# Weights of eight routed experts behind an attention stage: four parked in every other unit, three loaded raw and split in place, blank rows written earlier

## The chip, the cores and the metric

One Trainium2 chip, and one of its cores. The metric is the device time of one execution in microseconds (us). Three executions of the kernel before were timed, and one more was taken with the hardware profiler.

## The reference

A layer in two halves. The first is a cross attention with 16 heads of 16 columns, from 4 batches of 512 queries to 1024 context rows; the second is a mixture of experts: every token goes through one shared expert and through the two most probable of eight routed ones. Everything is float32.

```python
x = x + tanh(g_xattn[0]) * xattn(layernorm(x), ctx, ctx, Wq, bq, Wk, bk, Wv, bv, Wo, bo)
z = layernorm(x)                                  # 4 x 512 x 256
shared = swiglu(z @ sw1 + sb1) @ sw2 + sb2        # one shared expert, 256 -> 512 -> 256
probs = softmax(z @ gate_w + gate_b)              # eight routed experts
cw = probs where the expert is in the top 2, else 0
routed = sum over e of cw[e] * (swiglu(z @ rw1[e] + rb1[e]) @ rw2[e] + rb2[e])
x = x + tanh(g_ffn[0]) * (shared + routed)
```

## The kernel before

Every matmul with float32 operands that must be exact is done on a high and a low part of each operand, so each expert's weights (a raw tile of 128 partitions x 1536 float32, 768 KB) are needed as two tiles, 1536 KB together.

The program is written out by hand for each engine, with semaphores. It has three stages.

- **Projections** (to about 112 us): queries, keys and values of all four batches are written to DRAM in parts.
- **Attention** (about 112 to 525 us): 16 units, numbered n = 0 to 15, each of 4 heads of one batch; units 12 to 15 are the last batch. A unit works in eight steps of 128 keys: PE makes scores two steps ahead (psS, line 1508), ACT takes their exponentials, PE multiplies them with the values (psO, line 1535). Beside that PE makes the score tiles whose row maxima the next unit needs (psM, line 1490) and DVE reduces them (line 1142). In step 3 of unit n, ACT copies the turned maxima and POOL splits them in three parts (`split_max`, lines 582 to 596) and stores them by three small DMAs into the last rows of `kq`, the tile of that unit's queries and keys. PE waits for these rows before the first score of unit n + 1, which stands in step 6 of unit n (line 1548). In the last batch the router's work for the first three batches stands between the steps of units 14 and 15; it begins with `r_attn(b)` (line 1582), which waits for `a_in`, the attention output of batch b that SP loads from DRAM (`load_output`, line 482).
- **Experts** (from about 525 us): router of the last batch, shared expert, POOL's scatter of the rows to their experts' regions (`scatter`, line 735), then 39 tiles of 128 rows, of which SP loads each (`load_tile`, line 537), PE multiplies (lines 1741 to 1778), ACT scales and POOL adds to the result by an indirect DMA (line 783).

Two engines issue the DMAs that matter here, each on one queue, in its program's order: SP (q1 in the profile) and POOL (q0).

In each of units 0 to 11 SP loads queries, keys and values of the same unit of the next batch, 12 + 1 DMAs (`load_unit`, `load_values`, lines 402 and 412), as soon as the unit's last values are done. This is called the bulk below: 1664 KB.

The weights take this way. Two experts are split straight into SBUF in units 0 and 1 (`prepare`, line 680). The other seven (`LATE`) are **parked**: in each of units 2 to 8, behind `split_max`, POOL takes a raw tile, subtracts its last row (`less_last_row`, line 668), splits it, stores both parts to DRAM (`w_parts`, lines 701 and 702) and issues the load of the next raw tile and of its last row, spread to all partitions (`raw_in`, line 706). From unit 13 on SP loads the parts back into their final place in SBUF (`late_weights`, line 450): four of these places are the four slots of `kq`, free one by one as the last batch's scores are done; the other three overlap tiles of the attention stage and are loaded at its end. PE's first expert tile waits for all seven (line 1795).

Tiles that may hold fewer than 128 rows read blank rows. POOL makes them behind the second of its four scatters (lines 753 to 760), a 1024 KB store to `acc` included; SP stores them to `zs` (lines 511 to 514) behind its last weight load.

```python
            def late_weights(e, nth):
                if nth:
                    sp.wait_ge(wl_ld, 16 * nth)
                sp.dma_start(wall[:, w_at(e):w_at(e) + WU]..., w_parts[e]).then_inc(wl_ld, 16)
```

## Time and profile before

| what | us |
|---|---|
| three executions, median (lowest to highest) | 701.99 (698.2 to 708.78) |
| the profiled execution | 705.23 |
| its span, first to last instruction | 703.4 |
| PE busy in the span | 631.0 (90%) |
| DVE, ACT, POOL busy | 482.6, 424.4, 280.8 |
| chain that ended last: on PE | 66% of the span |
| chain that ended last: on the max rows' DMA, kq<-msb | 6.1% of the span |

Times inside the profile are counted from the span's start. A line of the timeline gives the start, the duration, engine, source line, operation, tiles (out<-in), shapes and count, and in brackets how long the engine idled before it and what ended that. The busy share of the DMA engines in a window is a mean over 16 engines; "GB/s" gives 40 equal slices of the window. A landing is counted from issue to completion. Names drop digits: `b_sh` is the tile `b2_sh`.

### The profile page before, as it was taken

The page shows a single profiled execution, that of the slowest core. Times are in us where ns is not written, and L with a number is a line of the kernel's source. Part 1 is how long each engine was busy: PE and PEld are TensorE (multiplying, and loading weights), DVE is VectorE, ACT ScalarE, POOL GpSimd, SP SyncE. Part 2 cuts the span into 40 slices and gives each one's busy share as a digit, 9 for nine tenths or more (in the row PEclk, how much of TensorE's full clock was granted, in tenths as well). Part 3 has the DMA queues.
Part 4 walks back from the last instruction along what each step waited for, and adds up shares of the span by engine and source line. Part 5 has one row for each costly group of instructions (what it writes and reads, how often), then busy time and mean ns, then how long its engine had stood idle before and what let it go on. Part 6 is the DMA issues. An engine that isn't in the chain of part 4 may idle for free.

```text
span 703.4 us, 12642 instructions
## 1 busy us (share of the span) xinstructions
PE 631.0 (90%) x3577; PEld 325.2 (46%) x3577; DVE 482.6 (69%) x804; ACT 424.4 (60%) x842; POOL 280.8 (40%) x318
## 2 busy tenths in 40 slices
PE   4996767999999989889899999999988989999990
PEld 3774632333323323223233333335447778888870
DVE  4787876888878768677688888884866774444430
ACT  4775343777777767667577777776752424555540
POOL 2443242424844553543521033113017742656552
PEclk9999996999999999999999999999998999999995
DMA  7999879675587678687587437105038776666645
GB/s 237 356 262 359 187 261 178 92 106 113 127 205 212 158 139 208 142 158 197 121 131 105 63 63 135 71 2 209 33 114 306 258 238 137 99 108 97 95 50 142
DMA packets 83607, 110.29 MB, mean 157 GB/s; under 512 B 16798, under 2 KB 64841, under 8 KB 82604
## 3 DMA queue, kind: packets, MB, share of 16 engines
q1 hardware_dynamic: 70268, 78.34, 47.8%
q0 software_dynamic: 13296, 31.42, 18.0%
q8 instruction: 22, 0.36, 0.2%
q14 instruction: 21, 0.17, 0.1%
HBM read 64.19 MB, written 47.34 MB: 159 GB/s over the span
## 4 chain that ended last, share of the span: by engine, by line
PE 66%; issue 11%; DMA 8%; POOL 6%; DVE 5%; ACT 1%; POOLq 1%; SPq 0%; ACTq 0%; DVEq 0%
PE psO L1535 15%; PE psS L1508 15%; PE psM L1490 13%; PE psH L1752 7%; DMA kq<-msb 6%; PE psY L1778 3%; POOL parts L603 3%; PE psH L1709 2%; PE psX L1603 1%; PE psX L1741 1%; PE psH L1763 1%; DMA acc<-ysb,ids 1%; PE psO L1578 1%; POOL kq L596 1%; PE psM L1508 1%
## 5 line engine op out<-in xcount | busy, mean ns | idle before, releaser
L1142 DVE TENSOR_REDUCE mneg<-psM 128x1 f32<-128x1024 f32 x240 | 282.7, 1219 | 80.8 <-PE psM L1490 80.7
L876 ACT ACTIVATE pr<-psS 128x512 f32<-128x512 f32 x488 | 266.7, 595 | 115.1 <-PE psS L1508 115.0
L1508 PE MATMUL psS<-kq 99*128 99x512 bf16 x488 | 154.7, 391 | 15.1 <-DMA kq<-msb 14.5
L1535 PE MATMUL psO<-pr,vt 128*32 128x512 f32 x1024 | 137.8, 610 | 0.0
L1490 PE MATMUL psM<-kq 96*128 96x512 bf16 x480 | 131.0, 395 | 4.4 <-DVE mneg L1142 2.6
L1508 PEld LDWEIGHTS psS<-kq 99*128 99x128 bf16 x488 | 40.4, 98 | 164.5 <-ACT pr L876 129.6
L585 POOL TENSOR_TENSOR msb<-mcp,none 16x128 bf16<-16x128 f32 x16 | 6.2, 389 | 202.6 <-ACT mcp L853 202.6
L783 POOL DMA_INDIRECT acc<-ysb,ids x39 | 60.2, 1543 | 59.7 <-ACT ysb L999 42.7
L1490 PEld LDWEIGHTS psM<-kq 96*128 96x128 bf16 x480 | 47.4, 100 | 65.5 <-DVE mneg L1142 8.1
L1752 PE MATMUL psH<-wall,zgT 128*128 x234 | 60.9, 396 | 1.4 <-DVE zgT L1373 1.4
L1379 DVE TENSOR_TENSOR rg<-psH,rs 128x256 f32<-128x256 f32 x39 | 16.6, 424 | 57.2 <-ACT rs L987 57.2
L603 POOL TENSOR_TENSOR parts<-kf,parts 128x512 bf16<-128x512 f32 x24 | 30.7, 1297 | 53.4 <-ACT parts L824 53.4
L1752 PEld LDWEIGHTS psH<-wall,zgT 128*128 128x128 f32 x234 | 41.1, 188 | 8.4 <-issue 1.6
L1535 PEld LDWEIGHTS psO<-pr,vt 128*32 128x32 f32 x1024 | 20.1, 108 | 36.6 <-issue 34.9
L1778 PE MATMUL psY<-wall,gT 128*128 x234 | 37.0, 294 | 0.0
L741 POOL DMA_INDIRECT zs<-zx,slot_u x32 | 32.3, 1009 | 11.3 <-issue 10.4
L987 ACT ACTIVATE rs<-psH 128x256 f32<-128x256 f32 x39 | 15.0, 384 | 33.8 <-PE psH L1752 33.8
L1778 PEld LDWEIGHTS psY<-wall,gT 128*128 128x128 f32 x234 | 30.2, 189 | 0.6
L999 ACT ACTIVATE ysb<-psY,zg 128x256 f32<-128x256 f32 x39 | 18.5, 475 | 17.3 <-PE psY L1778 17.3
L596 POOL DMA_DIRECT2D kq<-msb x48 | 23.9, 502 | 4.7 <-POOL msb L591 4.7
L1709 PE MATMUL psH<-zT,wall 128*128 128x512 f32 x96 | 25.5, 421 | 0.0
L1448 PE MATMUL psV<-wAH,tH 128*128 128x256 f32 x64 | 16.0, 336 | 10.5 <-DVE tL L1060 10.5
(250 smaller groups left out, 844.4 us busy)
## 6 DMA issues: line engine op xcount, KB each, us to landing
kq<-k_parts SPq DMA_DIRECT2D x96, 128.0 KB, 7.2
wall<-w_parts SPq DMA_DIRECT2D x7, 1536.0 KB, 7.0
w_parts<-wraw POOLq DMA_DIRECT2D x11, 768.0 KB, 5.0
v_pad<-vst SPq DMA_DIRECT2D x16, 512.0 KB, 9.0
vt<-v_pad SPq DMA_DIRECT2D x16, 512.0 KB, 9.5
k_parts<-parts SPq DMA_DIRECT2D x16, 384.0 KB, 7.4
kq<-q_parts SPq DMA_DIRECT2D x96, 64.0 KB, 6.4
zg<-zs SPq DMA_DIRECT2D x39, 136.0 KB, 2.4
```

Of the source, the lines that this page charges most:

```text
L596: nc.gpsimd.dma_start(qst[SROWS + s:SROWS + s + 1, u], msb[:, parity, s, :]).then_inc(m_ld[u], 16)
L603: nc.gpsimd.tensor_tensor(parts[:, c, m, 2], kf[:, m], parts[:, c, m, 1], ALU.subtract).then_inc(k_ok, 1)
L741: nc.gpsimd.indirect_dma_start(out=zs[:, :], out_offset=bass.IndirectOffsetOnAxis(ap=slot_u[:, b, k * QT + t:k * QT + t + 1], axis=0), in_ ...
L783: nc.gpsimd.indirect_dma_start(out=acc[:, :], out_offset=bass.IndirectOffsetOnAxis(ap=ids[:, i:i + 1], axis=0), in_=ysb[:, i % YB], in_off ...
L876: nc.scalar.activation(pr[:, slot, j], score_bank(s, j), ACT.Exp, scale=SCALE).then_inc(e_done, 1)
L1142: V.tensor_reduce(mneg[:, parity, i:i + 1], psM[:, i % 2], X_AXIS, ALU.max, negate=True).then_inc(m_free, 1)
L1490: last = mm(psM[:, i % 2, half * BLK:(half + 1) * BLK], qst[0:SROWS, slot, h, qt * P:(qt + 1) * P], kst[0:SROWS, slot, h, half * BLK:(half ...
L1508: mm(score_bank(s, j), kst[:, slot, j, kt * P:(kt + 1) * P], qst[:, slot, j], start=True, stop=True).then_inc(s_full, 1)
L1535: last = mm(psO[j * VW:(j + 1) * VW, u % 2], vt[:, u, k, j * VW:(j + 1) * VW], pr[:, k % 4, j], start=(k == 0), stop=(k == KT - 1), skip_g ...
L1709: last = mm(psH[:, j, ab], w1(SH, wp)[:, 4 * k + m], zT(b)[:, zp, k], start=(i == 0 and k == 0), stop=(i == 2 and k == DT - 1))
L1752: last = mm(psR[:, i % 2], zgT[:, i % 2, zp, k], wall[:, bass.ds(w + (12 * wp + 4 * k), 4)].rearrange("p a c -> p (a c)"), start=(n == 0 a ...
L1778: last = mm(psQ[:, i % 2, 0:D], gT[:, i % 2, gp, k], wall[:, bass.ds(w + (12 * wp + 8 + 2 * k), 2)].rearrange("p a c -> p (a c)"), start=F ...
```

## The change

- Four experts (`PARKED`) are parked instead of seven, at half the rate: a raw tile is loaded behind the maxima of units 4, 6 and 8 and split and stored in units 3, 5, 7 and 9.
- Three experts (`PLACED`) are not parked. When the scores of units 12, 13 and 14 are done, SP loads a raw tile into the freed slot of `kq` (`place`, five DMAs: 127 of 128 partitions of the raw tile, two pieces of the last row, the bias row, and the last row spread to 128 partitions), and POOL splits it there (`split_placed`) in units 13 and 14 and behind the last bias addition. The experts' places in SBUF turn by three so that these are the first three slots of `kq`.
- The blank rows are made by POOL in unit 11 and stored by SP right behind the first load of `a_in`, in unit 12.
- The first parked expert's load waits for all three splits; the last two come behind the loads of expert tiles 0 to 3 and 4 to 7. PE waits for the weights by a count (`wl_pos`) read from the table, once per group of tiles, instead of for all of them.

```diff
+PLACED = 3
+PARKED = LATE - PLACED
...
+        placed_raw = nc.alloc_sbuf_tensor_at("placed_raw", [P, PLACED, 2 * WCOLS], F32, offset=kq_at)
...
         def w_at(e):
-            return LU + WU * e if e < LATE else WU * (e - LATE)
+            return LU + WU * ((e + LATE - NG) % LATE) if e < LATE else WU * (e - LATE)
...
-            def late_weights(e, nth):
-
-                if nth:
-                    sp.wait_ge(wl_ld, 16 * nth)
+            def late_weights(e):
+
+                n = e - PLACED
+                if n:
+                    sp.wait_ge(wl_ld, 16 * n)
+                    sp.sem_inc(wl_pos, 1)
+                else:
+                    sp.wait_ge(wl_pos, PLACED)
                 sp.dma_start(wall[:, w_at(e):w_at(e) + WU].rearrange("p u c -> p (u c)").bitcast(F32),
-                             w_parts[e]).then_inc(wl_ld, 16)
+                             w_parts[n]).then_inc(wl_ld, 16)
+
+            def place(e):
+
+                raw, row = placed_raw[:, e, WCOLS:2 * WCOLS], placed_raw[:, e, 0:2 * FF]
+                sp.dma_start(raw[0:P - 1], wexp[raw_of(e), 0:P - 1]).then_inc(pl_ld[e], 16)
+                for half in (0, 4 * FF):
+                    sp.dma_start(raw[P - 1:P, half:half + 2 * FF], wexp[raw_of(e), P - 1:P, half:half + 2 * FF]).then_inc(pl_ld[e], 16)
+                sp.dma_start(raw[P - 1:P, 2 * FF:4 * FF], b1_rows[raw_of(e):raw_of(e) + 1]).then_inc(pl_ld[e], 16)
+                sp.dma_start(row, wexp[raw_of(e), P - 1:P, 2 * FF:4 * FF].to_broadcast([P, 2 * FF])).then_inc(pl_ld[e], 16)
...
-            sp.wait_ge(wp_st, 32 * LATE)
+            sp.wait_ge(fill_ok, 2)
+            spare_rows = zs[NR * REGION:SLOTS].rearrange("(k p) c -> p k c", p=P)
+            sp.dma_start(spare_rows[:, :, 0:264], fill[:, 0:264].unsqueeze(1).to_broadcast([P, SPARES, 264])).then_inc(fill_st, 16)
+            sp.dma_start(spare_rows[:, :, 264:272], spare_ids).then_inc(fill_st, 16)
+            sp.wait_ge(b1_st, 16)
             for u in range(NG):
+                unit_dmas(NB - 1, u, True)
+                if u:
+
+                    sp.wait_ge(s_full, HG * KT * (UNITS - NG + u))
+                    place(u - 1)
                 if u == 2:
                     load_output(1)
-                unit_dmas(NB - 1, u, True)
-                if u:
-
-                    sp.wait_ge(s_full, HG * KT * (UNITS - NG + u))
-                    late_weights(LATE - NG + u - 1, u - 1)
-                if u == 2:
                     load_output(2)
             sp.wait_ge(s_full, HG * KT * UNITS)
-            late_weights(LATE - 1, NG - 1)
+            sp.wait_ge(wp_st, 32 * PARKED)
+            late_weights(PLACED)
...
             for i in range(4):
                 load_tile(i)
+
+            sp.wait_ge(o_taken, UNITS + 1)
+            sp.wait_ge(at_full, NB)
+            late_weights(PLACED + 2)
             store_base(2)
             store_base(3)
-            for i in range(4, TILES_R):
+            for i in range(4, 8):
+                load_tile(i)
+            late_weights(PLACED + 3)
+            for i in range(8, ZG):
+                load_tile(i)
+            sp.wait_ge(wl_ld, 16 * PARKED)
+            sp.sem_inc(wl_pos, 1 + NE - LATE)
+            for i in range(ZG, TILES_R):
                 load_tile(i)
...
+            def split_placed(e):
+
+                hi, lo = w_half(e, 0), w_half(e, 1)
+                raw, row = placed_raw[:, e, WCOLS:2 * WCOLS], placed_raw[:, e, 0:2 * FF]
+                pool.wait_ge(pl_ld[e], 80)
+                nc.gpsimd.tensor_tensor(raw[:, 0:2 * FF], raw[:, 0:2 * FF], row, ALU.subtract).then_inc(pl_c, 1)
+                nc.gpsimd.tensor_tensor(raw[0:P - 1, 2 * FF:4 * FF], raw[0:P - 1, 2 * FF:4 * FF], row[0:P - 1], ALU.subtract).then_inc(pl_c, 1)
+                pool.wait_ge(pl_c, 3 * e + 2)
+                nc.gpsimd.tensor_copy(hi, raw).then_inc(pl_c, 1)
+                pool.wait_ge(pl_c, 3 * e + 3)
+                nc.gpsimd.tensor_tensor(lo, raw, hi.bitcast(F32), ALU.subtract).then_inc(wl_pos, 1)
...
-                elif n < 2 + LATE:
-                    stage(n - 2)
+                elif n in (3, 5, 7, 9):
+                    stage((n - 3) // 2)
+                elif n in (4, 6, 8):
+                    raw_in((n - 2) // 2)
+                elif n >= UNITS - 3:
+                    split_placed(n - UNITS + 3)
             bias_x(NB - 1)
+            split_placed(PLACED - 1)
...
-            pe.wait_ge(wl_ld, 16 * LATE)
...
             for i in range(TILES_R + 2):
                 if i < TILES_R:
+                    if i in placed_at:
+
+                        pe.wait_ge(wl_pos, placed_at[i])
                     tile_first(i)
```

`blank_rows` holds the lines 753 to 760 of before unchanged. The tables of DVE (line 1285) hold the expert's number plus one and the turned places, by one instruction more.

Where the change moves instructions, the programs compare as follows; line numbers are each kernel's own, and the brackets name the semaphores waited for.

SP, before, from the last batch's first DMA to the blank rows (`wall` is the weights' place, `b_sh` the shared expert's bias):

```order
L481 DMA a_in<-attn 128x1024 [waits a_stored1,a_stored0]
L454 DMA wall<-w_parts 128x3072 [waits s_full,staged_stored]
L485 DMA a_in<-attn 128x1024 [waits at_full]
L454 DMA wall<-w_parts 128x3072 [waits late_weights_in,s_full]
L485 DMA a_in<-attn 128x1024 [waits at_full]
L454 DMA wall<-w_parts 128x3072 [waits late_weights_in,s_full] x2
L504 DMA b_sh<-b_parts 3x256 [waits shared_bias_blank,bias_stored,pv_done]
L454 DMA wall<-w_parts 128x3072 [waits late_weights_in]
L454 DMA wall<-w_parts 128x3072 [waits late_weights_in,at_full,o_taken]
L454 DMA wall<-w_parts 128x3072 [waits late_weights_in]
L513 DMA zs<-zg 128x7x264 [waits fill_ok]
L514 DMA zs<-zg 128x7x8
```

SP, now, from the same place to the second and third load of `a_in`:

```order
L501 DMA a_in<-attn 128x1024 [waits a_stored1,a_stored0]
L509 DMA zs<-zg 128x7x264 [waits fill_ok]
L510 DMA zs<-zg 128x7x8
L471 DMA placed_raw<-wexp 127x1536 [waits s_full,b1_rows_stored]
L473 DMA placed_raw<-wexp 1x512 x2
L474 DMA placed_raw<-b_rows 1x512
L475 DMA placed_raw<-wexp 128x512
L471 DMA placed_raw<-wexp 127x1536 [waits s_full]
L473 DMA placed_raw<-wexp 1x512 x2
L474 DMA placed_raw<-b_rows 1x512
L475 DMA placed_raw<-wexp 128x512
L505 DMA a_in<-attn 128x1024 [waits at_full] x2
```

The blank rows now stand ahead of all weights, and two placed experts ahead of the second `a_in`; the third follows the third `a_in`, and the first load from `w_parts` follows that.

POOL, before, one parked unit, from the max rows' DMAs to the next raw load (`aT` takes the last row):

```order
L596 DMA kq<-msb 1x16x128 [waits mt_split]
L596 DMA kq<-msb 1x16x128 x2
L672 DMA raw<-b_rows 1x16x32 [waits raw_in0]
L674 TENSOR_TENSOR raw<-raw,aT 128x512 [waits last_rows_in]
L675 TENSOR_TENSOR raw<-raw,aT 127x512
L697 CAST wraw<-raw 128x1536 [waits staged_stored,b1_rows_in,less_last_row]
L699 TENSOR_TENSOR raw<-raw,wraw 128x1536 [waits staged_hi]
L701 DMA w_parts<-wraw 128x1536 [waits staged_lo]
L702 DMA w_parts<-raw 128x1536
L708 DMA wraw<-wexp 128x1536
L666 DMA aT<-wexp 128x512
```

POOL, now, units 4 and 5, from the max rows' DMAs of the one to the first subtraction in the other:

```order
L622 DMA kq<-msb 1x16x128 [waits mt_split]
L622 DMA kq<-msb 1x16x128 x2
L715 DMA wraw<-wexp 128x1536 [waits staged_stored]
L689 DMA aT<-wexp 128x512
L611 TENSOR_TENSOR msb<-mcp,none 16x128 [waits mt_copied]
L613 TENSOR_TENSOR mcp<-mcp,msb 16x128 [waits m_chain]
L615 TENSOR_TENSOR msb<-mcp,none 16x128 [waits m_chain]
L617 TENSOR_TENSOR msb<-mcp,msb 16x128 [waits m_chain]
L622 DMA kq<-msb 1x16x128 [waits mt_split]
L622 DMA kq<-msb 1x16x128 x2
L695 DMA wraw<-b_rows 1x16x32 [waits raw_in0]
L697 TENSOR_TENSOR wraw<-wraw,aT 128x512 [waits last_rows_in]
```

The raw load now stands a whole unit ahead of the split that needs it, and right behind the max rows instead of at the unit's end.

## Rows read from the trace of the kernel before

**Rows 1.** Timeline of POOL: the first instruction of `split_max` in six units

```profile
177.19 0.39 POOL L585 TENSOR_TENSOR msb<-mcp,none 16x128 bf16<-16x128 f32 x1 [10.04 <-ACT mcp L853]
...
200.71 0.39 POOL L585 TENSOR_TENSOR msb<-mcp,none 16x128 bf16<-16x128 f32 x1 [8.26 <-ACT mcp L853]
...
277.51 0.39 POOL L585 TENSOR_TENSOR msb<-mcp,none 16x128 bf16<-16x128 f32 x1 [10.05 <-ACT mcp L853]
...
359.92 0.39 POOL L585 TENSOR_TENSOR msb<-mcp,none 16x128 bf16<-16x128 f32 x1 [11.12 <-ACT mcp L853]
...
383.50 0.39 POOL L585 TENSOR_TENSOR msb<-mcp,none 16x128 bf16<-16x128 f32 x1 [19.30 <-ACT mcp L853]
```

**Rows 2.** DMA queues, 276 to 289 us (a parked unit; 40 slices, then landing)

```profile
GB/s 167 126 110 139 148 110 120 123 148 110 136 114 120 148 101 145 104 129 134 113 121 96 110 123 112 236 295 285 278 269 115 1 0 0 0 0 0 0 0 0
...
kq<-msb POOLq DMA_DIRECT2D x3, 4.0 KB, 6.6
```

**Rows 3.** DMA queues, 382 to 400 us (a unit without parking)

```profile
GB/s 107 143 281 290 278 237 3 0 0 0 9 9 9 1 0 0 0 0 0 0 0 0 0 0 0 0 0 0 0 0 0 0 123 178 239 107 225 100 114 139
...
kq<-msb POOLq DMA_DIRECT2D x3, 4.0 KB, 1.5
```

**Rows 4.** Timeline of SP's queue, start of the last batch

```profile
432.12 0.37 SPq L481 DMA_DIRECT2D a_in<-attn  x1
437.22 0.34 SPq L454 DMA_DIRECT2D wall<-w_parts  x1
```

**Rows 5.** DMA queues, 432 to 437 us: packets, MB, share; then landings

```profile
q1 hardware_dynamic: 144, 0.52, 32.4%
...
a_in<-attn SPq DMA_DIRECT2D x1, 512.0 KB, 3.3
kq<-msb POOLq DMA_DIRECT2D x3, 4.0 KB, 2.5
```

**Rows 6.** The page's DMA issues: the blank rows' store

```profile
zs<-zg SPq DMA_DIRECT2D x1, 924.0 KB, 5.0
```

**Rows 7.** DMA queues, 525.4 to 525.9 us: the load of `b2_sh`, 3 partitions

```profile
DMA packets 6, 0.00 MB, mean 3 GB/s; under 512 B 3, under 2 KB 6, under 8 KB 6
```

**Rows 8.** DMA queues, 437 to 444 us: one load of `late_weights`, 1536 KB

```profile
q1 hardware_dynamic: 144, 1.57, 60.9%
...
wall<-w_parts SPq DMA_DIRECT2D x1, 1536.0 KB, 6.4
```

**Rows 9.** Timeline of PE: `r_attn(1)` in unit 14

```profile
486.26 1.04 PE L1596 MATMUL psX<-idn,a_in 128*128 128x128 f32 x8
```

**Rows 10.** Windows: busy us of PE, PEld, DVE, ACT, POOL, then PEclk, DMA share, GB/s

```profile
109.00:111.00 2.00, 0.00 (x0) 0.00 (x0) 0.60 (x1) 0.00 (x0) 1.00 (x4) 0.50 1.17 133
...
115.00:117.00 2.00, 2.00 (x6) 0.56 (x4) 1.94 (x2) 1.19 (x2) 0.00 (x0) 0.50 1.13 128
```

**Rows 11.** The same view, the expert tiles

```profile
581.00:675.00 94.00, 94.00 (x600) 82.29 (x601) 41.21 (x145) 49.15 (x141) 50.94 (x33) 1.00 0.62 104
```

**Rows 12.** Timeline of POOL: one parked expert's first subtraction and last

```profile
182.41 1.29 POOL L674 TENSOR_TENSOR wraw<-wraw,aT 128x512 f32<-128x512 f32 x1
...
186.54 3.45 POOL L699 TENSOR_TENSOR wraw<-wraw 128x1536 fp32r<-128x1536 f32 x1
```

**Rows 13.** Timeline of POOL: the instruction ahead of the scatters

```profile
524.24 0.31 POOL L747 MEMSET b_sh<- 128x256 bf16 x1 [40.57 <-PE psO L1535]
```

**Rows 14.** Timeline of SP's queue: tiles 0 to 3, two base stores, tiles from 4

```profile
573.62 3.16 SPq L543 DMA_DIRECT2D zg<-zs  x4
577.17 3.72 SPq L519 DMA_DIRECT2D acc<-xs  x2
581.39 17.90 SPq L543 DMA_DIRECT2D zg<-zs  x12
```

**Rows 15.** Timeline of PE: the turns of tiles 0 and 1, and of tile 4

```profile
579.00 0.60 PE L1741 MATMUL psX<-idn,zg 128*128 128x128 f32 x4
...
585.90 0.38 PE L1741 MATMUL psX<-idn,zg 128*128 128x128 f32 x2
```

More of the change, by code:

```diff
@@ L281, in w2, with w_half @@
             return wall[:, w_at(e) + 12 * part + 8:w_at(e) + 12 * part + 12]
+        def w_half(e, part):
+            return wall[:, w_at(e) + 12 * part:w_at(e) + 12 * (part + 1)].rearrange("p u c -> p (u c)")
         def g_parts(b):
@@ L305, in add_waits, with placed @@
                 tab[0:1, at:at + n], engines=(engine,), min_val=16, max_val=16 * TAB)[1]
+        def placed(engine, at, n):
+            return nc.values_load_multi_w_load_instructions(
+                tab[0:1, at:at + n], engines=(engine,), min_val=1, max_val=NE)[1]
         T_W, T_E, T_ROW, T_WAIT = NR, NR + TAB, NR + 2 * TAB, NR + 3 * TAB
@@ L504, in _ @@
             sp.dma_start(b2_sh[0:3], b2_parts[:, NR * D:NE * D]).then_inc(b2_in, 16)
[L505 to L514 removed]
+            late_weights(PLACED + 1)
             def store_base(b):
@@ L680, in prepare @@
             def prepare(nth, e, r):
-                hi, lo = (wall[:, w_at(e) + 12 * part:w_at(e) + 12 * (part + 1)].rearrange("p u c -> p (u c)")
-                          for part in range(2))
+                hi, lo = w_half(e, 0), w_half(e, 1)
                 nc.gpsimd.tensor_copy(hi, wraw[:, r]).then_inc(pool_c, 1)
@@ L687, in prepare, with raw_in @@
                 pool.wait_ge(w_ok, nth + 1)
-            def stage(e):
-                raw, hi = raw_at(e), wraw[:, 1]
-                pool.wait_ge(raw_ld[0], 16 * (2 + e))
-                less_last_row(1 + e, e, raw)
-                if e:
-                    pool.wait_ge(wp_st, 32 * e)
+            def raw_in(q):
+                if q:
+                    pool.wait_ge(wp_st, 32 * q)
+                nc.gpsimd.dma_start(wraw[:, 0], wexp[raw_of(PLACED + q)]).then_inc(raw_ld[0], 16)
+                last_row_in(1 + q, PLACED + q)
@@ L697, in stage @@
+            def stage(q):
+                raw, hi = wraw[:, 0], wraw[:, 1]
+                pool.wait_ge(raw_ld[0], 16 * (2 + q))
+                less_last_row(1 + q, PLACED + q, raw)
                 nc.gpsimd.tensor_copy(hi.bitcast(F32R), raw).then_inc(wp_hi, 1)
-                pool.wait_ge(wp_hi, e + 1)
+                pool.wait_ge(wp_hi, q + 1)
                 nc.gpsimd.tensor_tensor(raw.bitcast(F32R), raw, hi, ALU.subtract).then_inc(wp_ok, 1)
-                pool.wait_ge(wp_ok, e + 1)
@@ L1781, in tile_second @@
                 last.then_inc(ry_full, 1)
-            tile_regs = {}
+            tile_regs, placed_at = {}, {}
             def tile_load(i, n):
                 w = table(mybir.EngineType.PE, T_W + i, n, LU + LATE * WU - WU)
-                e = table(mybir.EngineType.PE, T_E + i, n, NE - 1)
+                e = table(mybir.EngineType.PE, T_E + i, n, NE)
+                placed_at[i] = placed(mybir.EngineType.PE, T_E + i + n - 1, 1)[0]
                 for j in range(n):
```

70 lines of the change are left out of this document (28 added, 42 removed).

## The prediction

> **What bounds the kernel now.** I read the page first: PE is busy 90% of the span, and the chain that ended last lies on PE for 66% and on the max rows' DMA (kq<-msb) for 6.1%. In the expert tiles PE is busy 94.00 of 94.00 us [rows 11]: nothing but fewer matmuls shortens that stage, and the change removes none there. So a gain can only come from the 6.1%, in the attention stage.
>
> Next I read POOL's timeline for the beat of the units. `split_max` starts at 177.19 in unit 2 and at 200.71 in unit 3: a beat of 23.52. It starts at 359.92 in unit 9 and 383.50 in unit 10: 23.58. Between them, from 200.71 to 359.92, lie six beats in 159.21 us, or 26.5 each, and among these the last three (277.51 to 359.92) take 27.5 each [rows 1]. Six beats at 23.52 would take 141.12, so **18.1 us** are lost in units 3 to 8.
>
> The DMA view tells why. In a parked unit SP's bulk moves until about 286.0, 8.5 us behind the split at 277.51, and the max rows land 6.6 us after issue [rows 2]. In a unit without parking the bulk is over by about 384.8, 1.3 us behind the split, and they land after 1.5 [rows 3]. The parked parts (1536 KB stored and 768 KB loaded in a unit) hold up the bulk, the max rows come through only as the bulk ends, and PE waits for them before the next unit's first score.
>
> **The change part by part.**
>
> *Half-rate parking.* Units 3, 5, 7 and 9 now store, units 4, 6 and 8 load. The trace has each kind alone. The bulk around unit 2's split meets raw loads only, since no part has been stored yet, and the beat is 23.52; around unit 9's split it meets only the stores of the last parked expert, and the beat is 23.58 [rows 1]. Neither loses anything, so I take the whole **-18.1**. If each unit kept half of its loss it would be -9.0, and that is the other bound. That the parks' POOL work (7.58 us from the first subtraction at 182.41 to 186.54 + 3.45 [rows 12]) is done four times instead of seven is worth nothing by itself: POOL idles 10 us ahead of its splits [rows 1].
>
> *Blank rows in unit 12.* 924 KB, which took 5.0 us to land when alone [rows 6], and 896 small rows now go out behind the first `a_in`, as the max rows of that unit are issued. These landed in 2.5 us beside `a_in` [rows 5] and will land some 4 us later. PE's loss is bounded by 0 and 5.0; the nearest rows are units with a landing of 6.6 [rows 2], whose beats lost 27.47 - 23.52 = 3.95. I take 3.5. It shifts unit 12 only, and what comes next swallows it.
>
> *The placed loads, on which the forecast rests.* What matters is how many DMA engines such a load gets. The load of `b2_sh`, 3 partitions, is 6 packets, 3 of them under 512 B: 3 of data and 3 of completion, so 3 engines [rows 7]. `a_in` and a load of `late_weights`, 128 partitions each, are 144 packets: 128 and 16, so 16 engines [rows 5, 8]. That fits equal shares of whole partitions, with as many engines, up to 16, as divide the count. `place` moves 127 partitions of 6144 B, and 127 is prime: by equal shares all 780 kB go to one engine.
>
> What one engine moves: 0.52 MB in 0.324 x 5.0 x 16 = 25.9 engine-us is 20.2 kB per us [rows 5]; 1.57 MB in 0.609 x 7.0 x 16 = 68.2 is 23.1 [rows 8], both with 16 engines sharing the memory. No row has an engine alone. I take 25.5, a tenth over rows 8 (larger rows, nobody to share with), an estimate; bounds 20.2 and 28, a fifth over. That makes 30.6 us, and with the engine's 16 KB of the spread row 0.7 more: **31.3 per expert**.
>
> The first `place` is issued at 437.22, where the first `late_weights` stood [rows 4]. Its engine is busy with `a_in` until 432.12 + 3.3 = 435.4 [rows 4, 5] and then with the blank rows, to about 439.2. Two experts end at 439.2 + 62.6 = 501.8. The second `a_in` stands behind both on the same queue, and one of its sixteen shares (32 KB) on the same engine: 1.3 more and some 0.5 to land is 503.6. `r_attn(1)`, which needs it, runs at 486.26 now [rows 9]. PE executes in order, so it stalls: **+17.3**. The 3.5 of unit 12 lie inside this.
>
> After so long a stall PE starts slowly. From 109 to 111 PE was idle and its clock 0.50; from 115 to 117 it was busy 2.00 of 2.00 and still at 0.50, that is 1.2 of 2.4 GHz [rows 10]. Some 6 us at half speed lose **+3.0** (bounds 0 and 4).
>
> The third `a_in` follows `r_attn(1)` at about 505.4, and the third `place` comes behind its share, from 507.6 to 538.9, landing at 539.4; the split (7.58) ends at 546.9. It stands ahead of the scatters on POOL. The instruction that opens them, at 524.24 [rows 13], would come at 524.24 + 20.3 = 544.5, so it is 2.4 late. Tile 0 is issued at 573.62 and the fourth tile by 576.78 [rows 14], while PE turns tiles 0 and 1 at 579.00 [rows 15]: at least 2.2 us of slack, so I book 0. SP waits for the same split before the first parked load and `b2_sh`, with later use: 0.
>
> *Late weights between the tiles.* The sixth expert's 1536 KB (6.4 us [rows 8]) now goes behind tiles 0 to 3, ahead of the base stores and tile 4. Issued at 576.8, it holds the engines to about 583; two base stores and tile 4's own way follow, and tile 4 lands near 587.5 instead of before its turn at 585.90 [rows 15]: **+1.6**, bounds 0 and 4. The seventh follows tile 7, further ahead of its use: 0.
>
> *Small things.* PE's wait and table read per group of tiles hide in a PE queue that is never empty [rows 11]; one DVE instruction more and POOL's blank rows gone from behind the second scatter: 0 each.
>
> **Sum**: -18.1 + 17.3 + 3.0 + 1.6 = +3.8 on the profiled execution's 705.23, or 709.0. The three runs' median, 701.99, lies 3.2 below that execution, so the forecast is **705.8**.
>
> The Trainium skill bears on this in "DMA: Bandwidth & Descriptors", section "Why a DMA increments its semaphore by 16 and not by 1": a transfer from SP uses the largest number of engines up to 16 that divides the slowest dimension, and it names 127 partitions as a case for one. It speaks against this change; the trace agrees for 3 and 128 [rows 5, 7], and no run so far shows 127.
>
> **The rivals.**
>
> *Many slow bytes (slower).* The single engine moves 20.2 kB per us, as in rows 5: 39.3 per expert. Two end at 517.8, and `r_attn(1)` starts at 519.6: +33.3. With 3.0 for the clock the scatters' natural start is 560.5; the third `place` runs from 523.6 to 562.9 and its split ends at 570.9: 10.4 late, less 2.2 of slack, +8.2. Sum -18.1 + 33.3 + 3.0 + 8.2 + 1.6 = +28.0, or 730.0. It decides from about 23 downward: at 23.1 (34.5 per expert) `r_attn(1)` is 23.7 late and the scatters 3.4 beyond their slack, +13.6, 715.6. For it: 20.2 is measured, on 4 KB rows. Against: rows 8 have 23.1 on larger rows with all engines busy.
>
> *Spread loads (faster).* If 127 partitions are dealt unevenly to 16 engines, a load takes less than rows 8's 6.4, no wait reaches `r_attn(1)`, and unit 12's 3.5 stays: -18.1 + 3.5 + 1.6 = -13.0, 689.0. For it: no row shows an odd count above 3. Against: rows 7.
>
> *Spread, and unit 12 free.* If moreover the max rows slip through between the blank rows, and tile 4 is in time, -18.1 is left: 683.9. Against: rows 2, where they wait for the bulk.
>
> By the Trainium skill ("DMA: Bandwidth & Descriptors", section "Queues, rings and completion order") an engine takes turns between queues at packet boundaries, so the max rows need not wait for the bulk. That is this rival's rule; the landing of 6.6 [rows 2] speaks against it.
>
> *The change doesn't do what it says.* Half-rate parks still lose half: -9.0 instead of -18.1, with all else as forecast, +12.9, 714.9.
>
> **How the numbers follow.** The forecast has a chance of 0.57; its own range is 700 (at 28 kB per us: 28.6 per expert, a stall of 11.9, -1.6) to 716 (at 23.1). The slow engine has 0.25, spread loads 0.08, spread with unit 12 free 0.04, half a loss kept 0.06. The measurement can tell about 2% from no change, that is 14.0 us: 688 and 716. Faster takes the last of the spread cases and a part of the first: 0.07. Slower takes the slow engine's 0.25 and a bit of what lies at 716: 0.26. Same is left with 0.67. The range for 8 times in 10 is 690 to 730.
>
> **What would show it.** Right: the starts of `split_max` 23.5 apart in units 2 to 9; a 127-partition load of `placed_raw` that takes 30 us or more while the DMA share is near a sixteenth (0.06); PE idle some 17 us ahead of `r_attn(1)`, ended by `a_in`, and a PEclk of 0.50 behind it; POOL idle ahead of `split_placed` on the same loads; a short gap before tile 4's turn. Wrong: placed loads that land in under 10 us (then spread), a stall over 25 us (the slow engine), beats above 24.5 in units 3 to 9 (parks that still hold up the bulk), or PE waiting longer in unit 12 than the 5.0 booked at most.

## The result, and the profile after

| | before | after |
|---|---|---|
| median, ten executions each (lowest to highest) | 706.06 us (697.02 to 710.86) | 715.68 us (712.69 to 718.17) |
| profiled execution, span | 703.4 us | 718.6 us |
| PE's mean granted clock | 0.962 | 0.951 |
| PE busy | 631.0 us | 631.4 us |

The ratio is 1.022, 95% interval [1.0186, 1.0254]: slower, by an amount that lies on both sides of 2%. (The ratios of this document leave out executions more than 1.5% above the fastest; with the kernel before these are many, and the medians of all, 715.68 over 706.06, give 1.014.) The forecast was 705.8, the range 690 to 730.

The profiled execution after, 720.39 us, is the slowest of its kernel, 4.7 over the median. PE's busy time, which holds what PE loses at a lower clock, is the same to 0.4 us, so the 15.2 us between the two spans are on balance time in which PE stands still; time at the lower clock is lost in other places than before, but no more of it (the lower mean clock in the table counts PE's idle time too). Where the 15.2 us came from is read by laying the same milestones of both traces side by side. First POOL's timeline, now, the start of `split_max` in units 2, 3, 9, 12 and 13:

```profile
178.59 0.39 POOL L611 TENSOR_TENSOR msb<-mcp,none 16x128 bf16<-16x128 f32 x1 [10.36 <-ACT mcp L893]
203.70 0.39 POOL L611 TENSOR_TENSOR msb<-mcp,none 16x128 bf16<-16x128 f32 x1 [20.39 <-ACT mcp L893]
...
344.84 0.39 POOL L611 TENSOR_TENSOR msb<-mcp,none 16x128 bf16<-16x128 f32 x1 [18.80 <-ACT mcp L893]
...
415.46 0.39 POOL L611 TENSOR_TENSOR msb<-mcp,none 16x128 bf16<-16x128 f32 x1 [15.49 <-ACT mcp L893]
...
442.45 0.39 POOL L611 TENSOR_TENSOR msb<-mcp,none 16x128 bf16<-16x128 f32 x1 [20.96 <-ACT mcp L893]
```

and of before the two of these that [rows 1] lack, units 12 and 13:

```profile
430.54 0.39 POOL L585 TENSOR_TENSOR msb<-mcp,none 16x128 bf16<-16x128 f32 x1 [17.56 <-ACT mcp L853]
...
454.06 0.39 POOL L585 TENSOR_TENSOR msb<-mcp,none 16x128 bf16<-16x128 f32 x1 [17.49 <-ACT mcp L853]
```

From unit 3 to unit 9 now take 141.14 us, where [rows 1] had 159.21: the 18.1 us are gained in full. From unit 12 to 13 take 26.99 instead of 23.52. Next the placed loads: SP's queue, now, and POOL's first instruction of each split with `b2_sh` behind the third (compare [rows 4] and [rows 13]).

```profile
417.77 0.38 SPq L501 DMA_DIRECT2D a_in<-attn  x1
...
422.15 0.29 SPq L471 DMA_DIRECT2D placed_raw<-wexp  x1
422.48 14.48 SPq L473 DMA_DIRECT2D placed_raw<-wexp  x2
...
449.10 0.23 SPq L471 DMA_DIRECT2D placed_raw<-wexp  x1
...
468.54 22.68 SPq L505 DMA_DIRECT2D a_in<-attn  x2
491.26 0.29 SPq L471 DMA_DIRECT2D placed_raw<-wexp  x1
```

```profile
456.10 1.27 POOL L735 TENSOR_TENSOR placed_raw<-placed_raw 128x512 f32<-128x512 f32 x1 [10.04 <-DMA placed_raw<-wexp]
...
487.67 1.26 POOL L735 TENSOR_TENSOR placed_raw<-placed_raw 128x512 f32<-128x512 f32 x1 [17.74 <-DMA placed_raw<-wexp]
...
525.34 1.26 POOL L735 TENSOR_TENSOR placed_raw<-placed_raw 128x512 f32<-128x512 f32 x1 [27.84 <-DMA placed_raw<-wexp]
...
533.11 0.31 POOL L795 MEMSET b_sh<- 128x256 bf16 x1
```

The experts land 33.95 us (456.10 - 422.15), 31.57 (487.67 - 456.10) and 34.08 us (525.34 - 491.26) apart from their issue or from the one ahead. The DMA view of 426 to 437 us, in which nothing else moves on SP's queue, has the engine alone that no row of before had:

```profile
DMA packets 49, 0.31 MB, mean 28 GB/s; under 512 B 0, under 2 KB 0, under 8 KB 48
...
q1 hardware_dynamic: 48, 0.29, 6.4%
```

6.4% is one engine in sixteen, and 0.29 MB in 0.064 x 11 x 16 = 11.3 engine-us is 25.7 kB per us (within some 5%, as the view rounds). PE's three longest waits from 470 to 600 us are for the second `a_in`, which stands behind these loads, for DVE, and for a tile (in total, times, longest):

```profile
PE psX L1638 <- DMA a_in<-attn: 13.8, 1, 13.8
PE psX L1692 <- DVE zx L1285: 5.5, 1, 5.5
PE psX L1783 <- DMA zg<-zs: 2.3, 1, 2.3
```

The windows show the clock behind the first of them (columns as in [rows 10]), and PE's timeline the turns of tiles 0 and 1, 2, 3, 4 and 5 (as [rows 15]):

```profile
490.00:492.00 2.00, 2.00 (x11) 0.94 (x13) 0.00 (x0) 1.10 (x2) 1.85 (x3) 0.50 0.17 20
494.00:496.00 2.00, 2.00 (x11) 1.76 (x10) 0.00 (x0) 1.08 (x2) 2.00 (x2) 0.99 0.04 18
```

```profile
589.64 0.63 PE L1783 MATMUL psX<-idn,zg 128*128 128x128 f32 x4
592.91 0.38 PE L1783 MATMUL psX<-idn,zg 128*128 128x128 f32 x2
594.55 0.38 PE L1783 MATMUL psX<-idn,zg 128*128 128x128 f32 x2
598.80 0.44 PE L1783 MATMUL psX<-idn,zg 128*128 128x128 f32 x2 [2.25 <-DMA zg<-zs]
602.87 0.58 PE L1783 MATMUL psX<-idn,zg 128*128 128x128 f32 x2
```

The ledger of the two profiled executions, in us; `psO` is PE's last use of it in unit 15, the end of the attention stage:

| milestone | before | after | difference | the step to here |
|---|---|---|---|---|
| split, unit 2 | 177.19 | 178.59 | +1.4 | +1.4 |
| split, unit 3 | 200.71 | 203.70 | +3.0 | +1.6 |
| split, unit 9 | 359.92 | 344.84 | -15.1 | -18.1 |
| split, unit 12 | 430.54 | 415.46 | -15.1 | 0 |
| split, unit 13 | 454.06 | 442.45 | -11.6 | +3.5 |
| `r_attn(1)` | 486.26 | 488.89 | +2.6 | +14.2 |
| last `psO` | 523.08 | 528.17 | +5.1 | +2.5 |
| `b2_sh` ahead of the scatters | 524.24 | 533.11 | +8.9 | +3.8 |
| turn of tiles 0, 1 | 579.00 | 589.64 | +10.6 | +1.8 |
| turn of tile 4 | 585.90 | 598.80 | +12.9 | +2.3 |
| span | 703.4 | 718.6 | +15.2 | +2.3 |

One line was not foreseen at all: the 5.5 us in which PE waits for DVE's `zx`. DVE's timeline at that place, and POOL's last subtraction of the third split beside it:

```profile
529.46 0.42 DVE L1276 TENSOR_TENSOR cmp<-pt 128x256 f32<-128x256 f32 x1
529.80 3.64 DVE L1277 TENSOR_TENSOR cmp<-pt 128x256 f32<-128x256 f32 x1
533.48 0.42 DVE L1278 TENSOR_TENSOR cmp<-cmp,trimask 128x256 f32<-128x256 f32 x1
```

```profile
529.46 3.70 POOL L740 TENSOR_TENSOR wall<-placed_raw,wall 128x1536 fp32r<-128x1536 f32 x1
```

Three instructions of the same shape on DVE; the middle one takes 3.64 us instead of 0.42, and ends 0.28 us, less than its usual time, behind POOL's (533.44 and 533.16). The trace of before has the same thing in the projections, which none of the rows above shows. DVE's line 1045 there, which takes 0.16 us at its shortest, and POOL beside it:

```profile
28.75 1.09 DVE L1045 TENSOR_TENSOR nt<-nt,veps 128x4 f32<-128x4 f32 x1
```

```profile
27.40 2.43 POOL L603 TENSOR_TENSOR parts<-kf,parts 128x512 bf16<-128x512 f32 x2 [4.33 <-ACT parts L824]
```

Here too DVE's instruction ends as POOL's two end (29.84 and 29.83).

### The profile page after: what moved, and what is told of

The parts are those of the page before. It is cut to its first block, busy times and chain, and to the rows that moved or that the text cites. A ratio compares the mean times of both kernels' runs of the same rounds, so it can differ in the third digit from the quotient of the medians.

```text
span 718.6 us, 12667 instructions
## 1 busy us (share of the span) xinstructions
PE 631.4 (88%) x3577; PEld 327.3 (46%) x3577; DVE 487.4 (68%) x805; ACT 424.4 (59%) x842; POOL 273.6 (38%) x303
## 4 chain that ended last, share of the span: by engine, by line
PE 65%; issue 10%; DMA 9%; DVE 5%; POOL 4%; SPq 3%; ACT 1%; POOLq 1%; ACTq 0%; DVEq 0%
PE psO L1577 16%; PE psS L1550 16%; PE psM L1532 13%; PE psH L1794 7%; PE psY L1820 3%; POOL parts L629 3%; DMA a_in<-attn 3%; DMA kq<-msb 3%; SPq L473 3%; PE psH L1751 2%; PE psX L1783 1%; DMA acc<-ysb,ids 1%; PE psH L1805 1%; PE psO L1620 1%; PE psX L1645 1%
## 5 line engine op out<-in xcount | busy, mean ns | idle before, releaser
L1532 PE MATMUL psM<-kq 96*128 96x512 bf16 x480 | 128.5, 389 | 4.7 <-DVE mneg L1182 3.0
L823 POOL DMA_INDIRECT acc<-ysb,ids x39 | 60.5, 1551 | 63.9 <-ACT ysb L1039 46.8
L1039 ACT ACTIVATE ysb<-psY,zg 128x256 f32<-128x256 f32 x39 | 18.5, 475 | 17.7 <-PE psY L1820 17.2
L1490 PE MATMUL psV<-wAH,tH 128*128 128x256 f32 x64 | 16.1, 336 | 11.6 <-DVE tL L1100 11.6
```

The costliest lines, as they stand in the source:

```text
L823: nc.gpsimd.indirect_dma_start(out=acc[:, :], out_offset=bass.IndirectOffsetOnAxis(ap=ids[:, i:i + 1], axis=0), in_=ysb[:, i % YB], in_off ...
L1532: last = mm(psM[:, i % 2, half * BLK:(half + 1) * BLK], qst[0:SROWS, slot, h, qt * P:(qt + 1) * P], kst[0:SROWS, slot, h, half * BLK:(half ...
```

## The experiments

The first four start from the changed kernel.

**The load cut at 112 and 15 partitions.**

```diff
-                sp.dma_start(raw[0:P - 1], wexp[raw_of(e), 0:P - 1]).then_inc(pl_ld[e], 16)
+                sp.dma_start(raw[0:112], wexp[raw_of(e), 0:112]).then_inc(pl_ld[e], 16)
+                sp.dma_start(raw[112:P - 1], wexp[raw_of(e), 112:P - 1]).then_inc(pl_ld[e], 16)
...
-                pool.wait_ge(pl_ld[e], 80)
+                pool.wait_ge(pl_ld[e], 96)
```

> The 127 partitions of a placed load are cut in two loads, 112 and 15, nothing else. Theory (127 go to one engine, and the second a_in stands behind two of them): each load lands in under 7 us instead of 32 to 34; PE's 13.8 us before r_attn(1) and the 2.5 at half clock behind it go; the third split ends well before the last batch's router, so that the 5.5 us in which PE waits for DVE's zx shrink to about 1, with 1 us of clock behind them: together about -22, a span near 697 against 718.6 of the changed kernel and 703.4 of the kernel before, 2% to 1% faster than before. Rival (the loads are slow for their source or their row size, whatever the number of engines): landings stay near 30 us, and the span stays at 718.

Measured: 699.11 us median, ratio to the kernel before 1.0007 [0.9959, 1.0055], span 697.5. That is 21.1 under the changed kernel's span, as expected; that it would be 1% to 2% faster than the kernel before was a miss: the kernel before's thirteen executions beside it have a median of 699.13, 6.1 under the profiled one's 705.23 (why they differ: below). `r_attn(1)` has lost its wait: it starts at 470.82, 15.4 ahead of [rows 9].

```profile
470.82 1.04 PE L1639 MATMUL psX<-idn,a_in 128*128 128x128 f32 x8
...
493.16 1.94 PE L1657 MATMUL psX<-idn,zx 128*128 128x128 f32 x8 [3.80 <-issue]
```

The third placed load, issued at 472.26, is split from 480.84 on, 8.6 us later instead of 34.1. So the 127 partitions on one engine were the stall. Where the text erred: the third split was to stand clear of the router; it stands beside the router of the third batch now, and PE waits 3.8 us there (the second line). The profile names nothing for this wait, but DVE's timeline does: three of the router's small instructions take 1.12, 1.31 and 3.29 us beside the split, where each takes 0.16 or 0.17 otherwise, and PE starts at 493.16, 0.1 behind the DVE instruction that frees its place (line 1231, to 493.06). Tile 4 is waited for 3.3 us.

**The same cut at 124 and 3.** In the edit above, 112 is 124.

```diff
-                sp.dma_start(raw[0:P - 1], wexp[raw_of(e), 0:P - 1]).then_inc(pl_ld[e], 16)
+                sp.dma_start(raw[0:124], wexp[raw_of(e), 0:124]).then_inc(pl_ld[e], 16)
+                sp.dma_start(raw[124:P - 1], wexp[raw_of(e), 124:P - 1]).then_inc(pl_ld[e], 16)
```

> The same cut at 124 and 3 partitions. Theory (equal shares: as many engines, up to 16, as divide the count): 124 = 4 x 31 goes to 4 engines, 31 rows of 6 KB each, at 0.25 us a row about 8 us, so the load lands some 9 us after issue, and the span is that of the cut at 112 and 15, within 2 us. Rival A (any cut spreads over 16 engines): lands in about 4 us. Rival B (slow whatever the cut): about 30 us.

Measured: 698.41 us, span 696.6, 0.9 from the cut at 112 and 15. The DMA view of 427 to 433 us, while the first placed load is under way behind the blank rows, and POOL's first instruction of the third split:

```profile
q1 hardware_dynamic: 97, 0.56, 25.6%
```

```profile
487.60 1.42 POOL L736 TENSOR_TENSOR placed_raw<-placed_raw 128x512 f32<-128x512 f32 x1 [9.64 <-DMA placed_raw<-wexp]
```

25.6% of sixteen is four engines, where the uncut load had one; together they move 0.56 MB in 6 us, some 93 kB per us. Equal shares explain 3, 124, 127 and 128 partitions with one rule, and rival A, that any cut is spread over all engines, falls. The third load, issued at 474.46, is split 13.1 us later, more than the 9 expected. That shows one thing more: the third split now stands 4.6 us further on, counted from unit 14's maxima, and PE's wait of 3.8 us is gone. From `split_max` of unit 14 to the last `psO` it takes 46.8 us (464.42 to 511.25), with the cut at 112 and 15 52.1 (462.22 to 514.30). The longest delays of DVE beside the split are 0.9 and 1.0 us there (1.06 for 0.17 and 2.33 for 1.38). What the split costs depends on which DVE instructions it meets.

**Four experts parked at full rate**, a raw load behind each store:

```diff
-                elif n in (3, 5, 7, 9):
-                    stage((n - 3) // 2)
-                elif n in (4, 6, 8):
-                    raw_in((n - 2) // 2)
+                elif n in (3, 4, 5, 6):
+                    stage(n - 3)
+                    if n < 6:
+                        raw_in(n - 2)
```

> The four experts are parked in units 3 to 6, a raw load behind each store, as the kernel before did; all else as in the changed kernel. Theory (store and load in one unit hold up the bulk and with it the max rows): three or four beats of units 3 to 7 rise from 23.5 to between 26 and 27.5, +8 to +13, a span of 727 to 731. Rival (the gain of half rate is not from the rate but from fewer experts): beats stay within 0.5 of 23.5, span 718 to 720.

Measured: 717.95 us, span 716.1; POOL's `split_max` starts in units 3 to 7 of that run:

```profile
202.63 0.39 POOL L611 TENSOR_TENSOR msb<-mcp,none 16x128 bf16<-16x128 f32 x1 [19.09 <-ACT mcp L893]
...
226.15 0.39 POOL L611 TENSOR_TENSOR msb<-mcp,none 16x128 bf16<-16x128 f32 x1 [2.72 <-ACT mcp L893]
...
250.16 0.39 POOL L611 TENSOR_TENSOR msb<-mcp,none 16x128 bf16<-16x128 f32 x1 [1.74 <-ACT mcp L893]
...
273.68 0.39 POOL L611 TENSOR_TENSOR msb<-mcp,none 16x128 bf16<-16x128 f32 x1 [1.68 <-ACT mcp L893]
...
297.20 0.39 POOL L611 TENSOR_TENSOR msb<-mcp,none 16x128 bf16<-16x128 f32 x1 [8.73 <-ACT mcp L893]
```

The beats are 23.52, 24.01, 23.52 and 23.52: a miss for the theory as it stood. The bytes of a unit are those of the kernel before, and 0.5 us is lost. What differs is that this code has one raw tile, so its load waits until both stores have landed; in the kernel before the load is issued right behind the stores. The runs on the kernel before, below, take this up.

**Blank rows behind the third placed load**, the placed loads still of 127 partitions:

```diff
             sp.dma_start(a_in[:], attn[0]).then_inc(a_ld, 16)
...
-            sp.wait_ge(fill_ok, 2)
...
-            sp.dma_start(spare_rows[:, :, 264:272], spare_ids).then_inc(fill_st, 16)
...
+            sp.wait_ge(fill_ok, 2)
...
+            sp.dma_start(spare_rows[:, :, 264:272], spare_ids).then_inc(fill_st, 16)
             sp.wait_ge(s_full, HG * KT * UNITS)
```

> SP stores the blank rows behind the third placed load instead of in unit 12; the placed loads are 127 partitions as in the changed kernel. Theory (the blank rows hold up unit 12's max rows, but their 3.5 us lie inside the wait for the placed loads): the beat from unit 12 to 13 falls from 27.0 to 23.5; the first two placed loads end up to 4 us earlier, since their engine is free earlier, and the span falls by 0 to 4. Rival (the placed load, which is issued while the max rows are under way, holds them up): the beat stays at 27 and the span at 718.

Measured: 715.61 us, span 713.8, 4.8 under. Unit 12's beat is 23.53 (412.84 to 436.37), so the blank rows were its 3.5 us. `r_attn(1)` starts at 484.83, 4.1 earlier, after a wait of 15.9 instead of 13.8. Of the 4.1, 2.6 were there when unit 12 began, before the edit acts (412.84 and 415.46), so the edit gains 1.4: the stall takes back 2.1 of the 3.5, as the forecast had it. The 4.8 of the span hold the same 2.6.

The next two join these, and take up the tile loads and the third split.

**The cut at 112 and 15, blank rows late, and tiles first:**

```diff
-            late_weights(PLACED + 2)
             store_base(2)
             store_base(3)
             for i in range(4, 8):
                 load_tile(i)
-            late_weights(PLACED + 3)
+            late_weights(PLACED + 2)
             for i in range(8, ZG):
                 load_tile(i)
+            late_weights(PLACED + 3)
```

> The cut at 112 and 15 partitions, blank rows behind the third placed load, and late weights behind tiles 4 to 7 and 8 to 10 instead of ahead of them. Against the cut alone (span 697.5): unit 12's beat 25.7 to 23.5, -2; the 3.3 us that PE waits for tile 4 and the clock behind it, -4.9: a span near 690.5. What is left over the attention stage is the third split beside the router, some 6 us. Rival (the tile waits are from the scatters, not from the late weights): tile 4 still waits 3 us, 695.

Measured: 697.22 us, span 695.4. Unit 12's beat is 23.52, and tile 4 turns at 576.92 with no wait, 1.83 behind tile 3 as in the kernel before; both steps came as expected. The span fell by 2.1 only. From `b2_sh` to the first turn it took 54.6 us where the cut alone took 51.95. The windows of this stretch, of this run and of the cut alone (columns as in [rows 10]):

```profile
515.47:570.07 54.60, 48.58 (x287) 40.23 (x287) 39.40 (x122) 18.01 (x28) 35.58 (x40) 0.94 0.46 159
```

```profile
515.46:567.41 51.95, 45.89 (x286) 38.02 (x287) 39.32 (x122) 18.01 (x28) 34.72 (x40) 1.00 0.49 167
```

The difference is PE's busy time, 48.58 against 45.89, at a mean granted clock of 0.94 against 1.00: TensorE ran some 6 us at 0.50 (1.2 GHz) from about 518 on. PE's waits ahead of that point are the same in both runs (1.05, 0.96 and 1.30 us; 1.05, 0.97 and 1.31), so why the clock fell in only one of them no run shows. That is 2.7 of the 4.8 us by which the span missed the text's; from `split_max` of unit 14 to the last `psO` the run is another 1.2 longer (53.3 against 52.1), with the clock at 0.50 for longer behind PE's 3.8 us. In this run the third split blocks a much smaller instruction of DVE:

```profile
483.92 3.29 DVE L1247 TENSOR_TENSOR nt<-nt,veps 128x4 f32<-128x4 f32 x1
...
487.64 0.16 DVE L1247 TENSOR_TENSOR nt<-nt,veps 128x4 f32<-128x4 f32 x1
```

```profile
483.74 3.45 POOL L741 TENSOR_TENSOR wall<-placed_raw,wall 128x1536 fp32r<-128x1536 f32 x1
```

Four elements a partition take 3.29 us, and 0.16 when POOL is idle. It is not work, it waits for POOL's instruction to end (487.21 and 487.19).

**Two placed, five parked**, the rest as in the run before:

```diff
-PLACED = 3
+PLACED = 2
...
-                elif n in (3, 5, 7, 9):
+                elif n in (3, 5, 7, 9, 11):
                     stage((n - 3) // 2)
-                elif n in (4, 6, 8):
+                elif n in (4, 6, 8, 10):
                     raw_in((n - 2) // 2)
...
             bias_x(NB - 1)
-            split_placed(PLACED - 1)
```

(SP loads the third freed slot from `w_parts`; blank rows are made in unit 12.)

> As the run before, but two experts are placed and five parked (stores in units 3, 5, 7, 9 and 11), so that no split stands beside the router of unit 15; blank rows are made in unit 12. Theory (the third split slows DVE and PE by some 6 us: in the cut alone the last batch's turn is 8.8 us early against the kernel before where unit 14 was 15.4 early): the gain at POOL's first scatter is 15 to 17.5 us, and the span is 683 to 686, some 2% under the kernel before. Rival (the router's loss has another cause, such as the earlier a_in): the span is that of the run before, near 690.

Measured: 689.56 us median (685.98 to 691.16), ratio 0.9926 [0.9893, 0.9959], span 684.2. The span came as expected, but in the lowest of six executions; the 2% came as 0.7% in the ratio (the medians of all, 689.56 over 700.23, give 1.5%). Against the run before, unit 14 is 2.2 earlier (458.82 and 461.01), and `b2_sh` ahead of the scatters 8.7 earlier:

```profile
506.80 0.31 POOL L798 MEMSET b_sh<- 128x256 bf16 x1 [34.44 <-PE psO L1580]
```

It stood at 515.47 with three placed. So 6.5 us of the last two units were the third split's in that run, PE's wait of 3.8 and the lower clock behind it. From unit 14 to the last `psO` it takes 46.8 us now, as it did with the cut at 124 and 3, where three are placed: again the split's place decides, not that there is one. PE's waits for DVE and for issue in that stretch are 1.3 us and less.

The last three are on the kernel before.

**The kernel before once more.**

> The kernel before once more, unchanged. Its executions spread over 14 us, those of the changed kernel over 6. Theory (the spread is the parked units' loss, which depends on how far each execution's bulk runs past the split): the beats of units 3 to 8 differ from 159.2 us by as much as the span differs from 703.4; everything else is within 1.5 us. Rival (the loss is always 18 us and the spread lies elsewhere): the six beats are 159 again, and the difference stands in the projections or the expert tiles.

Measured: 709.73 us, span 707.8. `split_max` in units 3, 4, 5 and 9:

```profile
201.52 0.39 POOL L585 TENSOR_TENSOR msb<-mcp,none 16x128 bf16<-16x128 f32 x1 [8.24 <-ACT mcp L853]
...
228.58 0.39 POOL L585 TENSOR_TENSOR msb<-mcp,none 16x128 bf16<-16x128 f32 x1 [10.00 <-ACT mcp L853]
...
259.56 0.39 POOL L585 TENSOR_TENSOR msb<-mcp,none 16x128 bf16<-16x128 f32 x1 [13.08 <-ACT mcp L853]
...
365.54 0.39 POOL L585 TENSOR_TENSOR msb<-mcp,none 16x128 bf16<-16x128 f32 x1 [10.95 <-ACT mcp L853]
```

Six beats in 164.02 us, 4.8 more than in [rows 1], and the span is 4.4 longer: this execution lost 22.9 in the parked units (31.0 in one beat alone), the first 18.1. So the gain to be had is not one number; the kernel before loses more or less from one execution to the next. The reason in the text holds only in part. The six beats of the first execution, of this one and of the kernel with one wait more (the next run):

```profile
200.71:359.92 159.21, 148.16 (x802) 46.02 (x798) 116.57 (x109) 107.96 (x205) 77.97 (x94) 0.96 0.75 165
```

```profile
201.52:365.54 164.02, 152.37 (x802) 46.03 (x798) 116.57 (x109) 108.01 (x205) 78.01 (x94) 0.93 0.76 161
```

```profile
201.18:342.47 141.29, 141.25 (x802) 44.70 (x798) 116.56 (x109) 107.98 (x205) 78.13 (x95) 1.00 0.71 189
```

The same 802 matmuls keep PE busy for 148.16, 152.37 and 141.25 us. PE stands still for 11.1, 11.7 and 0.0 us, each time for the max rows. The rest of the loss, 7.0 and 11.2, is time at the lower clock behind these waits (0.50 from 239 to 248 in the long beat). So the two executions differ mostly by their clock, not by how long PE waits.

**The kernel before with one wait more.**

```diff
                 if e + 1 < LATE:
+                    pool.wait_ge(wp_st, 32 * (e + 1))
                     raw_in(e + 1)
```

> The kernel before with one wait more: POOL issues the next raw load only when both stores of the unit have landed; seven experts are parked in units 2 to 8 as before. Theory, as mended by the run at full rate (not the bytes of a unit count, but that store and load stand in the queue together and push the bulk's end past about 7 us behind the split): the beats of units 3 to 8 fall to 23.5 to 24.2, the six take 141 to 145 us, and the span falls to 686 to 690, about 2% under the kernel before. Rival (the bytes of a unit count): the six beats stay above 150.

Measured: 688.63 us median, four executions from 688.42 to 688.80, ratio 0.9908 [0.9876, 0.994], span 686.5. The starts in units 3 and 9 are 201.18 and 342.47: six beats in 141.29, all seven experts parked in units 2 to 8 as before. The DMA view of 271 to 284 us, around unit 6's split at 271.89 (as [rows 2]):

```profile
GB/s 129 117 132 121 115 112 102 200 295 284 291 328 463 366 473 416 422 441 333 343 118 2 0 0 2 4 0 0 0 0 0 0 0 0 0 0 0 0 0 0
...
kq<-msb POOLq DMA_DIRECT2D x3, 4.0 KB, 4.1
```

The transfers end at about 277.8, 5.9 us behind the split, and the max rows land 4.1 us after issue, where [rows 2] had 8.5 and 6.6. PE bears 5.9 and not 8.5: it has no wait for the max rows in any of the six beats. So bytes alone cost nothing; it is how long the transfers run past the split, and it is enough to hold the load back until the stores are done. The 2% expected came as 0.9% in the ratio (the medians of all, 688.63 over 700.23, give 1.7%).

**That kernel with blank rows early.** POOL's block for the blank rows (lines 753 to 760 of before) stands in unit 12, and SP's stores of them ahead of the wait for the last scores:

```diff
+                elif n == 12:
+                    blank_rows()
...
+            sp.wait_ge(fill_ok, 2)
+            sp.dma_start(spare_rows[:, :, 0:264], fill[:, 0:264].unsqueeze(1).to_broadcast([P, SPARES, 264])).then_inc(fill_st, 16)
+            sp.dma_start(spare_rows[:, :, 264:272], spare_ids).then_inc(fill_st, 16)
             sp.wait_ge(s_full, HG * KT * UNITS)
             late_weights(LATE - 1, NG - 1)
```

> The kernel before with the wait for both stores (as in the run of that name) and, of the change, only the blank rows: POOL makes them in unit 12, behind the max rows, and SP stores them behind its third load from w_parts, before the last scores end. Theory (POOL's scatter stage is shortened by the 2.8 us that the changed kernel's variants show from POOL's first scatter to PE's first turn, 52.0 against 54.8): span 683 to 684.5, about 2.5 us under the spaced kernel's 686.5. Rival (PE's shared expert, not POOL, sets the first turn, and the 2.8 come from PE's clock): within 1 us of 686.5.

Measured: 689.47 us median (687.46 to 690.54), ratio 0.9902 [0.9864, 0.994], span 688.7. From `b2_sh` to the first turn 55.10 us (509.20 to 564.30) against 55.01 without the edit: the rival. The blank rows in POOL's scatter stage cost nothing there. (The span is 2.2 over that of the run without the edit, but unit 2 already starts 2.5 later, 179.91 against 177.41.) The mean granted clock of the stretch is 0.94 in both; in the two runs that took 52.0, the cut alone and two placed, it is 1.00, and PE is busy for 45.89 us instead of 48.91 and 48.82. So the difference is PE's clock, as the rival had it.

## Why the prediction was right and where it was wrong

The forecast was a small loss, 705.8; the measured time lies inside its range, but 9.9 us over it. By the steps of the prediction, in the profiled executions:

- *Half-rate parking, -18.1*: -18.1, exact for that execution of before. The reason given was too simple in two ways. Not what a unit moves counts, but whether store and load stand in the queue together; full rate with a wait between them loses 0.5 us in all (four experts) or 0.2 (seven). And only 11.1 of the 18.1 are PE's wait for the max rows; 7.0 are the lower clock behind it, which makes the term differ from one execution to the next, 18.1 and 22.9 in the two profiles of before.
- *Blank rows in unit 12, 3.5, swallowed by the next wait*: 3.5, and without them unit 12's beat is 3.5 shorter and the stall 2.1 longer.
- *127 partitions on one engine at 25.5 kB per us, 31.3 us each*: one engine at 25.7; the second expert took 31.6. The stall with unit 12's share was to be 17.3 and was 17.7 (3.5 + 14.2).
- *The clock behind it, 3.0*: 2.5, at 0.50 (1.2 GHz) from 490 to 492 and 0.99 from 494 on.
- ***"at least 2.2 us of slack, so I book 0" for the third split* is the step that failed.** Its end was 3.8 late instead of 2.4 (533.11 against 524.24 + 5.1), but PE turned tile 0 without a wait, so the late scatters were not what it waited for. What cost was the split's place. It ran from 525.34 to 533.16 beside the last router on DVE, and DVE's instruction waited for POOL's to end, PE for DVE. From the last `psO` to the first turn 5.5 us were lost (10.6 - 5.1). PE's wait for `zx` is 5.2 to 5.7 us long in the three traces in which the split stands there (this one, full rate, blank rows late) and 0.95 to 0.97 in the other eight. Of the 5.5, waits of PE are 4.1, all told, and 1.4 is busy time at the lower clock (51.03 us busy instead of 49.67). The cut alone shows the same split costing PE 3.8 beside another router, the cut at 124 and 3 shows it costing nothing 4.6 us further on. The prediction looked for the split's end and did not ask what POOL's work does to DVE while it runs. Its rows could not have priced it, but the trace that they are from could: in the projections DVE's two-input instructions of 0.16 us take 0.91 to 1.09 beside POOL's, until these end.
- *Tile 4, +1.6 (0 to 4)*: 2.3 of wait and 1.4 of clock behind it (tile 5 turns 4.07 behind tile 4 instead of 2.64), 3.7. The mechanism was right, the term mis-sized by the clock. Without the late weights ahead of it the wait is gone.
- *Not foreseen*: 3.0 up to unit 3, and 0.9 behind the last turns. The 3.0 can't be laid to the change: the seven traces with its code start unit 3 between 199.9 and 203.7, the four of the kernel before and its variants between 200.7 and 203.6.
- *The last step, 3.2 taken off because the three runs' median lies so far below the profiled execution*, had no ground. The two profiles of before differ by what they lose in the parked units, and the change takes that loss away, so it does not hand the difference on. Without this step the forecast is 709.0, 6.7 under the median.

The misses add up: 0.4 - 0.5 + 5.5 + 2.1 + 3.0 + 0.9 = 11.4, and 3.8 + 11.4 is the 15.2 of the spans. All but one have the same sign, so nothing cancelled; the time lies in the range because the range had room for 5.5 us that the prediction put at 0.

The Trainium skill's rule that the number of engines is the largest up to 16 that divides the count ("DMA: Bandwidth & Descriptors", section "Why a DMA increments its semaphore by 16 and not by 1") is borne out: 127 kept one engine busy (6.4% of sixteen), 124 four (25.6%). For the step that failed there is a line in the Trainium skill's "GPSIMD Engine Reference", section "Specifications": GpSimd shares its SBUF interfaces with VectorE, with contention where a VectorE instruction has two SBUF inputs. The traces agree, 3.64 us for 0.42 and 3.29 for 0.16, both TENSOR_TENSOR. The line gives no price; the trace of before does.

## What to carry to other kernels

Look at the count of partitions of every load on a critical queue: 127 of 128 cost this kernel 14 us of PE, and two loads of 112 and 15 none. Before work is taken away from a crowded stretch, try to space it: one wait between store and load gave the kernel before 688.6 us, as good as the best rebuilt version (689.6). When elementwise work is moved on POOL, ask what DVE does in those microseconds, not only whether POOL is in time, and look in the trace at hand for DVE instructions that take longer beside POOL. When a stretch takes longer, compare PE's busy time and its granted clock before looking for another wait.

## What the runs showed of the hardware that was not expected

- A DVE instruction of four elements a partition with two tensor inputs took 3.29 us beside POOL's 3.45 us subtraction, 0.16 otherwise. Two of one tensor input (TENSOR_SCALAR) took 1.12 and 1.31 us beside the split's shorter instructions, 0.17 otherwise (the cut at 112 and 15).
- SP itself is held by a load on one engine: the two small loads behind it took 14.48 us to issue (422.48), where [rows 4] show 0.3 to 0.4 for one DMA; with the cut at 112 and 15 they took 0.54.
- The ten executions of the kernel before differ by 14 us. In its two profiles the parked units account for 4.8 us, of which 4.2 are PE's busy time at the lower clock. With the load held back four executions lay within 0.4 us; with the blank rows moved as well six lay within 3.1.
- The same stretch from `b2_sh` to the first turn took 52.0 us at a mean granted clock of 1.00 and 54.6 at 0.94, behind the same waits.
